# Where the causal masks stand in the score groups of an attention and routed-expert block, on one Trainium2 core

## The chip, the cores and the metric

The kernel runs on one core of one Trainium2 chip. The metric is the device time of one execution in microseconds (us). TensorE is called PE here, its weight loads PEld, VectorE DVE, ScalarE ACT, GpSimd POOL.

## What is computed

The input x has 8 batches of 512 rows and 512 columns. It is normalised to xn, goes through an attention and through a routed expert layer, and the two results are multiplied and added to x:

```
xn  = layernorm(x)
q   = rope(xn @ Wq) (8 heads of 64)      k, v = xn @ Wk, xn @ Wv (2 heads, each for 4 query heads)
out = softmax(where(causal, q k^T / 8, NEG)) @ v
geo = softmax(where(causal, qp[:, None] * kp[None, :], NEG)) @ v     (qp, kp: one number per row and head)
s   = (out + head_scale * (geo - out)) @ Wo
g   = silu(routed expert layer of xn, 2 of 8 experts per row)
x   = x + s * g
```

The part around the change is the two score matrices of each of the 8 x 8 = 64 heads (batch and head together are numbered g = 0 to 63) and their causal masks.

## The kernel before

Every engine has its own program, written out by hand, and semaphores between them. After a preparation (weights split in high and low parts, the sparse weights of the expert layer), a loop over g runs from -6 to 63 (`step(g)` on PE and ACT, `heads_step(g)` on DVE, a loop on POOL). Step g computes the scores of head g + 1, turns the weights of head g round and multiplies those of head g - 1 with the values. Into the steps the normalisation, projection and rotation of the next batch are woven (tile t: transposed and projected for q in every other step, for the rest in the steps between), and the routing of the rows. Behind the loop come 71 expert tiles (L1020 to L1022) and 32 tiles of the output projection (L1033 to L1035).

A head's rows are four blocks of 128 queries, i = 0 to 3; block i needs the first 128 (i + 1) keys. The rows of a block lie in a PSUM bank of 512 columns. There are three banks for scores, `SG[0]` to `SG[2]`, and six groups take them in turn: s3 (block 3, bank 0), s2 (block 2, bank 1), g3 (block 3 of the second score matrix, the rank-one one, bank 2), s01 (blocks 1 and 0, bank 0), g2 (bank 1), g01 (bank 2). A block of a group is written by

- two products with the parts of the keys, `K1` and `K2` (L797, L798, 32-bit operands), or one product with `KG` (L812) in the rank-one groups,
- and one product of the identity with the mask in bf16, `identb` and `maskN` (L799, L814), which adds -1e30 above the diagonal of the block's last 128 columns.

```
pe.matmul(bank[:, at_:end], q, K1[:, v, 0:end - at_], start=True, stop=False)
pe.matmul(bank[:, at_:end], q, K2[:, v, 0:end - at_], start=False, stop=False)
last = pe.matmul(bank[:, end - P:end], identb[:], maskN[:], start=False, stop=True)
```

`start=True` overwrites, `start=False` adds to what stands there. The last mask of a group raises `sc_full` (s groups) or `gs_full` (rank-one groups).

The order on PE in a step: `values(g-1, 3)` (L836, 64 columns each), s2, g3, `values(g-1, 2)`, s01, `weight_rows(g, 0)` (L711 into `cb`, transposes), `q_rows(g+2)` (L711 into `work`), `values(g-1, 1)` and `(g-1, 0)`, g2, `weight_rows(g, 1)`, transposes of the batch work, g01, `weight_rows(g, 2)`, s3 of head g + 2, and the projections (L728 to L730). g3 waits for `kg_made`, the row of `KG` that POOL makes (L619); POOL makes it two heads ahead, but in the steps with g mod 8 = 3 eight scatters of `pair_d` (L660) stand before the next one.

DVE takes a row maximum of each s block (`row_max`, L1380, waits for `sc_full`), in the order: `inverse_sums(g)` (L1386), maximum of block 3, `ratios(g)`, `combine(g, 3)` (L1399), maximum of block 2, in the steps with g mod 8 = 4 `geo_columns` (L1338 to L1357), `combine(g, 2)`, maxima of blocks 1 and 0, `combine(g, 1)`, `combine(g, 0)`.

ACT takes the exponentials (`exp_scores`, L1110, waits for the maximum; `exp_rank_one`, L1121, waits for `gs_full`) and copies what PE transposed: exp of s3, of s2, of g3, `take_weights(g, 0)` (L1129, `CTS`), copies of the projection (L1067, L1074 to L1076), exp of blocks 1 and 0, the copy to `QT` (L1094), exp of g2, `take_weights(g, 1)`, the copy to `XTH` (L1058) in every other step, exp of g01, `take_weights(g, 2)`. A group's bank is free for PE when the exponentials of it are done. PE's projection for q waits for `XTL` (DVE L1304), which waits for `XTH`.

Of the kernel before, what the change touches and what calls it, by code (L numbers as in the profile page):

```python
# [14 lines left out]
P = 128  # L15
# [26 lines left out]
BANK = {"s3": 0, "s2": 1, "g3": 2, "s01": 0, "g2": 1, "g01": 2}  # L42
# [5 lines left out]
def batch_at(g, r):  # L48
    n = (g - r) // H + 1
    return n if (g - r) % H == 0 and 1 <= n < B else None  # L50
# [39 lines left out]
def route_at(g):  # L90
    return g // H if g >= 0 and g % H == 1 else None
# [12 lines left out]
def build(nc, x, Wq, Wk, Wv, Wo, head_scales, gate_w, ffn_W, atoms, expert_atom_weights, importance,  # L104
# [11 lines left out]
    with ExitStack() as ctx:  # L116
        def sem(name):
            return ctx.enter_context(nc.semaphore(name))

        def psum(name, shape, dt=F32):  # L120
            return ctx.enter_context(nc.psum_tensor(name, shape, dt))

        def keep(name, shape, dt=F32):
            return ctx.enter_context(nc.sbuf_tensor(name, shape, dt))
# [3 lines left out]
        identb = keep("identb", [P, P], BF16)  # L128
# [44 lines left out]
        SG = [psum(f"sg{k}", [P, 512]) for k in range(3)]  # L173
# [7 lines left out]
        def sb(name, shape, dt=F32):  # L181
            return attn.enter_context(nc.sbuf_tensor(name, shape, dt))
# [76 lines left out]
        maskN = sb("maskN", [P, P], BF16)  # L259
# [32 lines left out]
        QG = [sb(f"QG{k}", [GROWS, T], F32R) for k in range(2)]  # L292
        KG = [*(sb(f"KG{k}", [GROWS, T], F32R) for k in range(2)), KG2]
        gw = KRX[1][0:E, :]
        QT = [sb(f"QT{k}", [P, T], F32R) for k in range(2)]
        K1 = sb("K1", [P, KVH, T], F32R)
        K2 = sb("K2", [P, KVH, T], F32R)
# [78 lines left out]
        sc_full = sem("sc_full")  # L376
        gs_full = sem("gs_full")
# [61 lines left out]
        def work_emptied(eng, name):  # L439

            eng.wait_ge(work_free[WHERE[name] % 2], WHERE[name] // 2 + 2)
# [4 lines left out]
        def wbank(name):  # L446
            return work[WHERE[name] % 2]
# [261 lines left out]
        def _(pe):  # L709
# [65 lines left out]
            def emptied_scores(g, group):  # L775

                if group in ("s3", "s2", "g3"):
                    done = (g - 1) * 8 + EXPS[{"s3": "s01", "s2": "g2", "g3": "g01"}[group]]
                else:
                    done = g * 8 + EXPS[{"s01": "s3", "g2": "s2", "g01": "g3"}[group]]  # L780
                if done > 0:
                    pe.wait_ge(l_made, done)

            def scores(g, group):
                n, h = g // H, g % H
                v = h // REP
                if group == "s3":
                    work_emptied(pe, ("qt", g))
                    if h % REP == 0:
                        work_emptied(pe, ("kh", n, v))  # L790
                        work_emptied(pe, ("kl", n, v))
                emptied_scores(g, group)
                bank = SG[BANK[group]]
                for i, at_ in {"s3": ((3, 0),), "s2": ((2, 0),), "s01": ((1, 0), (0, 2 * P))}[group]:
                    end = at_ + P * (i + 1)
                    q = QT[g % 2][:, i * P:(i + 1) * P]
                    pe.matmul(bank[:, at_:end], q, K1[:, v, 0:end - at_], start=True, stop=False)  # L797
                    pe.matmul(bank[:, at_:end], q, K2[:, v, 0:end - at_], start=False, stop=False)  # L798
                    last = pe.matmul(bank[:, end - P:end], identb[:], maskN[:], start=False, stop=True)  # L799
                last.then_inc(sc_full, 1)  # L800

            def rank_one(g, group):
                n, h = g // H, g % H
                if group == "g3":
                    pe.wait_ge(kg_made, g + 1)
                    if h == 0:
                        work_emptied(pe, ("tq", n))
                emptied_scores(g, group)
                bank = SG[BANK[group]]
                for i, at_ in {"g3": ((3, 0),), "g2": ((2, 0),), "g01": ((1, 0), (0, 2 * P))}[group]:  # L810
                    end = at_ + P * (i + 1)
                    pe.matmul(bank[:, at_:end], QG[n % 2][:, i * P:(i + 1) * P], KG[g % 3][:, 0:end - at_],  # L812
                              start=True, stop=False)
                    last = pe.matmul(bank[:, end - P:end], identb[:], maskN[:], start=False, stop=True)  # L814
                last.then_inc(gs_full, 1)

            def weight_rows(g, k):

                pe.wait_ge(c_made, g * NI + (1, 2, 4)[k])
                u = g * 3 + k  # L820
                if u >= 2:
                    pe.wait_ge(ct_made, u - 1)
                at_ = (OFF[3], OFF[2], OFF[1])[k]
                for j in range((4, 3, 3)[k]):
                    last = tr(CB[u % 2][:, j * P:(j + 1) * P], PT[g % 2][:, at_ + j * P:at_ + (j + 1) * P])
                last.then_inc(ct_full, 1)

            def values(g, i):

                n, h = g // H, g % H  # L830
                if i == NI - 1 and g > 0:
                    pe.wait_ge(ao_made, g)
                pe.wait_ge(ct_made, g * 3 + {3: 1, 2: 2, 1: 3, 0: 3}[i])
                for j in range(i + 1):
                    o = OFF[i] + j * P
                    last = pe.matmul(O[:, i, :], CTS[:, g % 2, o:o + P], V[:, n % 3, j, h // REP, :],  # L836
                                     start=j == 0, stop=j == i)
                if i == 0:
                    last.then_inc(o_full, 1)
# [24 lines left out]
            def step(g):  # L864

                ahead, now, behind = 0 <= g < NG - 1, g >= 0, g > 0
                if behind:
                    values(g - 1, 3)
                if ahead:
                    scores(g + 1, "s2")  # L870
                    rank_one(g + 1, "g3")
                if behind:
                    values(g - 1, 2)
                if ahead:
                    scores(g + 1, "s01")
                if now:
                    weight_rows(g, 0)
                if 0 <= g < NG - 2:
                    q_rows(g + 2)
                if behind:  # L880
                    values(g - 1, 1)
                    values(g - 1, 0)
                if ahead:
                    rank_one(g + 1, "g2")
                if now:
                    weight_rows(g, 1)
                for v, r in ((0, R_K0), (1, R_K1)):
                    n = batch_at(g, r)
                    if n is not None:
                        k_rows(n, v)  # L890
                n = batch_at(g, R_GEO)
                if n is not None:
                    geo_rows(n)
                if route_at(g) is not None:
                    route_counts(route_at(g))
                t = tile_at(g, R_XT)
                if t is not None:
                    transpose_x(t)
                if ahead:
                    rank_one(g + 1, "g01")  # L900
                if now:
                    weight_rows(g, 2)
                if -1 <= g < NG - 2:
                    scores(g + 2, "s3")
                if t is not None:
                    project_q(t)
                t = tile_at(g, R_PB)
                if t is not None:
                    project_rest(t)
                n = batch_at(g, R_MAX)  # L910
                if n is not None:
                    geo_maxima(n)
                if g == NG - 2:
                    list_rows()
# [9 lines left out]
            for k in range(NC):  # L924
                last = tr(SG[2][:, 64 + k * E:64 + (k + 1) * E], gw[:, k * P:(k + 1) * P], E)
# [12 lines left out]
            for n in range(NSC):  # L938
                last = pe.transpose(SG[0][:, n * E:(n + 1) * E], imp_sb[:, n * P:(n + 1) * P], ident[A:A + E, A:A + E])
            last.then_inc(pre["pe"], 1)  # L940
            for n in range(NSC):
                last = pe.matmul(SG[1][:, n * E:(n + 1) * E], at_sb[:, n * P:(n + 1) * P], awT[:],
                                 start=True, stop=True)
# [6 lines left out]
            for n in range(NSC):  # L950
                m, o = n // (NSC // 2), n % (NSC // 2) * E * J4
                for a in range(3):
                    last = pe.matmul(SG[m][:, o:o + E * J4], EQ[:, n * P:(n + 1) * P], UPX[:, n, a, :],
                                     start=a == 0, stop=a == 2)
# [6 lines left out]
            for n in range(NSC):  # L961
                last = pe.matmul(SG[1][:, n:n + 1], EQB[:, n * P:(n + 1) * P], ones_row[:, 0:1], start=True, stop=True)
# [3 lines left out]
            for k in range(NC):  # L966
                work_wait(pe, work_free, ("w", k))
                for r in range(NC):
                    last = tr(wbank(("w", k))[:, r * P:(r + 1) * P], WF[:, r, k * P:(k + 1) * P])
# [9 lines left out]
            scores(0, "s3")  # L979
            scores(0, "s2")  # L980
            rank_one(0, "g3")
            scores(0, "s01")
            rank_one(0, "g2")
            rank_one(0, "g01")
# [819 lines left out]
```

## Time and profile before

| | us |
|---|---|
| median of 3 executions | 1123.98 (1122.18 to 1126.5) |
| the profiled execution | 1126.23 |
| its span | 1124.5 |
| PE busy in it | 1015.7 (90%), 6584 matmuls |
| DVE, ACT, POOL busy | 721.2, 607.1, 462.3 |

The profiled execution is 2.25 us above the median and 1.73 us longer than its span. In the chain of work that ended last PE holds 50%, DVE 12%, POOL 11%, ACT 11%, DMA 9%. The loop over the heads ends at about 750 us of the span; from 800 us on PE is busy without a gap in the expert tiles. A step of the loop takes 7.1 to 16.3 us, and the eight steps of a batch 85.7 us (353.5 to 439.2 us of the span).

### The profile page before, as it was taken

The page shows a single profiled execution, that of the slowest core. Times are in us where ns is not written, and L with a number is a line of the kernel's source. Part 1 is how long each engine was busy: PE and PEld are TensorE (multiplying, and loading weights), DVE is VectorE, ACT ScalarE, POOL GpSimd, SP SyncE. Part 2 cuts the span into 40 slices and gives each one's busy share as a digit, 9 for nine tenths or more (in the row PEclk, how much of TensorE's full clock was granted, in tenths as well). Part 3 has the DMA queues.
Part 4 walks back from the last instruction along what each step waited for, and adds up shares of the span by engine and source line. Part 5 has one row for each costly group of instructions (what it writes and reads, how often), then busy time and mean ns, then how long its engine had stood idle before and what let it go on. Part 6 is the DMA issues. An engine that isn't in the chain of part 4 may idle for free.

```text
span 1124.5 us, 19544 instructions
## 1 busy us (share of the span) xinstructions
PE 1015.7 (90%) x6584; PEld 855.8 (76%) x6584; DVE 721.2 (64%) x1689; ACT 607.1 (54%) x1732; POOL 462.3 (41%) x411
## 2 busy tenths in 40 slices
PE   3877989989989989989989989888999999999997
PEld 2856877877877877877877878777788888887776
DVE  3685767767766766775775775757544444445778
ACT  2143877887766766767767678756111211113332
POOL 3051261261374474464474352334222222206664
PEclk9788999999999999999999989968999999999999
DMA  8101241252221231220121110537544454448997
GB/s 266 64 1 57 85 86 75 99 91 75 59 40 22 59 40 21 58 41 22 45 54 13 30 20 21 224 106 244 160 161 158 159 160 161 158 141 288 402 401 283
DMA packets 66462, 130.72 MB, mean 116 GB/s; under 512 B 14174, under 2 KB 23582, under 8 KB 65656
## 3 DMA queue, kind: packets, MB, share of 16 engines
q1 hardware_dynamic: 48608, 93.41, 25.4%
q0 software_dynamic: 17760, 36.07, 11.8%
q8 instruction: 57, 0.93, 0.4%
q14 instruction: 37, 0.30, 0.1%
HBM read 76.40 MB, written 53.04 MB: 115 GB/s over the span
## 4 chain that ended last, share of the span: by engine, by line
PE 50%; DVE 12%; POOL 11%; ACT 11%; DMA 9%; issue 7%; SPq 0%; DVEq 0%; POOLq 0%; ACTq 0%
PE O L836 7%; DMA out<-FO 5%; POOL pair_d L660 5%; PE sg L1021 5%; PE sg L1022 4%; PE sg L1020 4%; PE work L711 4%; PE work L728 3%; PE cb L711 3%; PE sg L797 3%; PE work L729 3%; PE work L730 3%; ACT PT L1110 3%; PE sg L798 2%; POOL KG L619 2%
## 5 line engine op out<-in xcount | busy, mean ns | idle before, releaser
L619 POOL TENSOR_SCALAR KG<-KRX,onehot 24x512 fp32r<-24x512 f32 x64 | 101.7, 1589 | 317.9 <-DVE PT L1399 317.5
L1110 ACT ACTIVATE PT<-sg,NM 128x512 f32<-128x512 f32 (+3 forms) x256 | 135.2, 539 | 133.0 <-DVE NM L1380 133.0
L836 PE MATMUL O<-V,CTS 128*128 128x64 f32 x1280 | 178.3, 282 | 0.0
L836 PEld LDWEIGHTS O<-V,CTS 128*128 128x128 f32 x1280 | 171.5, 203 | 2.3
L1380 DVE TENSOR_REDUCE NM<-sg 128x1 f32<-128x512 f32 (+3 forms) x256 | 116.1, 474 | 56.2 <-PE sg L799 54.9
L1121 ACT ACTIVATE GT<-sg,NMG 128x512 f32<-128x512 f32 (+3 forms) x256 | 137.0, 549 | 11.5 <-PE sg L814 11.2
L692 POOL DMA_INDIRECT XG<-xn_d,TLI x71 | 73.4, 1033 | 168.4 <-PE work L711 82.4
L1399 DVE SCALAR_TENSOR_TENSOR PT<-GT,RR,PT 128x512 f32<-128x512 f32 (+3 forms) x256 | 135.1, 549 | 2.3
L1129 ACT ACTIVATE CTS<-cb 128x384 f32<-128x384 f32 (+1 forms) x192 | 105.4, 549 | 27.0 <-PE cb L711 26.9
L797 PE MATMUL sg<-K,QT 128*128 128x512 f32 (+3 forms) x256 | 103.2, 404 | 8.6 <-ACT PT L1110 6.1
L728 PE MATMUL work<-WXH,XTH 128*128 128x512 f32 (+1 forms) x256 | 95.9, 375 | 15.5 <-DVE XTL L1304 15.5
L711 PE MATMUL cb<-ident,PT 128*128 128x128 f32 x640 | 108.4, 287 | 0.0
L812 PE MATMUL sg<-KG,QG 72*128 72x512 f32 (+3 forms) x256 | 95.4, 402 | 12.6 <-POOL KG L619 12.5
L1020 PE MATMUL sg<-DPH,XGTH 128*128 x216 | 90.8, 420 | 6.9 <-DVE XGTL L1709 3.8
L703 POOL DMA_INDIRECT FY<-y_d,posi x64 | 67.8, 1059 | 58.1 <-DMA y_d<-YG 28.0
L1716 DVE TENSOR_SCALAR YG<-sg,GL 128x512 f32<-128x512 f32 x54 | 40.5, 750 | 78.8 <-PE sg L1022 76.6
L1021 PE MATMUL sg<-DPL,XGTH 128*128 x216 | 90.4, 418 | 0.0
L729 PE MATMUL work<-WXL,XTH 128*128 128x512 f32 (+1 forms) x256 | 90.3, 353 | 0.0
L730 PE MATMUL work<-WXH,XTL 128*128 128x512 f32 (+1 forms) x256 | 89.8, 351 | 0.0
L1022 PE MATMUL sg<-DPH,XGTL 128*128 x216 | 86.9, 402 | 0.0
L798 PE MATMUL sg<-K,QT 128*128 128x512 f32 (+3 forms) x256 | 84.3, 329 | 0.0
L1242 ACT ACTIVATE XGTH<-work 128x512 fp32r<-128x512 f32 x52 | 30.6, 593 | 97.8 <-PE work L711 97.8
(247 smaller groups left out, 2454.3 us busy)
## 6 DMA issues: line engine op xcount, KB each, us to landing
y_d<-YG SPq DMA_DIRECT2D x71, 256.0 KB, 2.0
xn_d<-XN SPq DMA_DIRECT2D x32, 256.0 KB, 2.0
upd_d<-DP SPq DMA_DIRECT2D x16, 512.0 KB, 2.7
DP<-upd_d SPq DMA_DIRECT2D x4, 2048.0 KB, 10.7
FX<-in_L_attn_x SPq DMA_DIRECT2D x32, 256.0 KB, 8.2
out<-FO SPq DMA_DIRECT2D x32, 256.0 KB, 7.6
X<-in_L_attn_x SPq DMA_DIRECT2D x28, 256.0 KB, 3.3
ao_d<-DP SPq DMA_DIRECT2D x14, 512.0 KB, 5.4
```

Of the source, the lines that this page charges most:

```text
L619: pool.tensor_scalar(KG[g % 3][0:24, :], KRX[n % 2][0:24, :], onehot[0:24, h:h + 1], None, ALU.mult) \
L711: return pe.transpose(dst, src, ident[0:rows, 0:rows])
L728: pe.matmul(dst, XTH[i][:, c, :], WXH[:, c, cols], start=c == 0, stop=False)
L729: pe.matmul(dst, XTH[i][:, c, :], WXL[:, c, cols], start=False, stop=False)
L797: pe.matmul(bank[:, at_:end], q, K1[:, v, 0:end - at_], start=True, stop=False)
L836: last = pe.matmul(O[:, i, :], CTS[:, g % 2, o:o + P], V[:, n % 3, j, h // REP, :], start=j == 0, stop=j == i)
L1020: pe.matmul(dst, XGTH[k][:, c, :], hi, start=c == 0, stop=False)
L1021: pe.matmul(dst, XGTH[k][:, c, :], lo, start=False, stop=False)
L1022: last = pe.matmul(dst, XGTL[k][:, c, :], hi, start=False, stop=c == NC - 1)
L1110: act.activation(PT[g % 2][:, OFF[i]:OFF[i] + w], SG[bank][:, at_:at_ + w], ACT.Exp, bias=NM[:, g % 2, i:i + 1], accum_out=LS[:, g % 2, 0, ...
L1121: act.activation(GT[:, g % 2, OFF[i]:OFF[i] + w], SG[bank][:, at_:at_ + w], ACT.Exp, bias=NMG[:, n % 2, i, h:h + 1], accum_out=LS[:, g % 2 ...
L1399: dve.scalar_tensor_tensor(PT[g % 2][:, cols], GT[:, g % 2, cols], RR[:, g % 2, i:i + 1], PT[g % 2][:, cols], ALU.mult, ALU.add).then_inc( ...
```

## The change

Two groups lose their own mask at their end and get it later: the mask of s2 and the mask of g3 are issued one after the other behind the product of g3 (`middle_masks`). In s01 and g01, which hold blocks 1 and 0 in one bank, the mask of block 1 is followed at once by the mask of block 0, which is now the first writer of its 128 columns (`start=True`), and block 0's products are added to it. s3 and g2 stay as they are. The number of matmuls and their sizes stay the same.

```
-                for i, at_ in {"s3": ((3, 0),), "s2": ((2, 0),), "s01": ((1, 0), (0, 2 * P))}[group]:
-                    ...
-                    last = pe.matmul(bank[:, end - P:end], identb[:], maskN[:], start=False, stop=True)
-                last.then_inc(sc_full, 1)
+                if group != "s01":
+                    products({"s3": 3, "s2": 2}[group], 0, True)
+                    if group == "s3":
+                        mask(group, 3, 0, False).then_inc(sc_full, 1)
+                else:
+                    products(1, 0, True)
+                    mask(group, 1, 0, False)
+                    mask(group, 0, 2 * P, True)
+                    products(0, 2 * P, False).then_inc(sc_full, 1)
+
+            def mask(group, i, at_, first):
+                end = at_ + P * (i + 1)
+                return pe.matmul(SG[BANK[group]][:, end - P:end], identb[:], maskN[:], start=first, stop=not first)
+
+            def middle_masks():
+                mask("s2", 2, 0, False).then_inc(sc_full, 1)
+                mask("g3", 3, 0, False).then_inc(gs_full, 1)
...
+                if group != "g01":
+                    products({"g3": 3, "g2": 2}[group], 0, True)
+                    if group == "g2":
+                        mask(group, 2, 0, False).then_inc(gs_full, 1)
+                else:
+                    products(1, 0, True)
+                    mask(group, 1, 0, False)
+                    mask(group, 0, 2 * P, True)
+                    products(0, 2 * P, False).then_inc(gs_full, 1)
...
                     scores(g + 1, "s2")
                     rank_one(g + 1, "g3")
+                    middle_masks()
```

On PE, from the values of block 3 to the transposes of `weight_rows(g, 0)`, a step reads so before (L797, L798 and L812 are the products, L799 and L814 the masks):

```order
L836 MATMUL O<-V,CTS 128x64 x3
L797 MATMUL sg<-K,QT 128x384 [waits l_made]
L798 MATMUL sg<-K,QT 128x384
L799 MATMUL sg<-maskN,identb 128x128
L812 MATMUL sg<-KG,QG 128x512 [waits l_made,kg_made]
L814 MATMUL sg<-maskN,identb 128x128
L836 MATMUL O<-V,CTS 128x64 [waits ct_made]
L836 MATMUL O<-V,CTS 128x64 x2
L797 MATMUL sg<-K,QT 128x256 [waits l_made]
L798 MATMUL sg<-K,QT 128x256
L799 MATMUL sg<-maskN,identb 128x128
L797 MATMUL sg<-K,QT 128x128
```

and so in the changed kernel (L798, L799 and L832 are the products, L814 every mask, L864 the values):

```order
L864 MATMUL O<-V,CTS 128x64 x3
L798 MATMUL sg<-K,QT 128x384 [waits l_made]
L799 MATMUL sg<-K,QT 128x384
L832 MATMUL sg<-KG,QG 128x512 [waits l_made,kg_made]
L814 MATMUL sg<-maskN,identb 128x128 x2
L864 MATMUL O<-V,CTS 128x64 [waits ct_made]
L864 MATMUL O<-V,CTS 128x64 x2
L798 MATMUL sg<-K,QT 128x256 [waits l_made]
L799 MATMUL sg<-K,QT 128x256
L814 MATMUL sg<-maskN,identb 128x128 x2
L798 MATMUL sg<-K,QT 128x128
L799 MATMUL sg<-K,QT 128x128
```

The mask of s2 has moved behind the product of g3 and behind that product's wait for `kg_made`; in s01 the mask of block 0 has moved ahead of block 0's two products.

## Rows read from the trace of the kernel before

**Rows 1.** Busy time by stretch: us, PE, PEld, DVE, ACT, POOL, PE clock, DMA
```profile
110.00:680.00 570.00, 520.37 (x3893) 448.85 (x3892) 396.71 (x1108) 422.91 (x1323) 271.40 (x220) 0.97 0.22 51
```
**Rows 2.** Timeline of PE, step of g = 25: start us, us, instruction
```profile
373.96 0.34 PE L798 MATMUL sg<-K,QT 128*128 128x384 f32 x1
374.14 0.23 PE L799 MATMUL sg<-maskN,identb 128*128 128x128 bf16 x1
374.18 0.48 PE L812 MATMUL sg<-KG,QG 72*128 72x512 f32 x1
374.50 0.23 PE L814 MATMUL sg<-maskN,identb 128*128 128x128 bf16 x1
374.57 0.83 PE L836 MATMUL O<-V,CTS 128*128 128x64 f32 x6
...
375.54 0.23 PE L799 MATMUL sg<-maskN,identb 128*128 128x128 bf16 x1
375.58 0.30 PE L797 MATMUL sg<-K,QT 128*128 128x128 f32 x1
375.72 0.28 PE L798 MATMUL sg<-K,QT 128*128 128x128 f32 x1
375.84 0.23 PE L799 MATMUL sg<-maskN,identb 128*128 128x128 bf16 x1
375.91 0.61 PE L711 MATMUL cb<-ident,PT 128*128 128x128 f32 x4
```
**Rows 3.** The same view, 512-column products with no mask between them
```profile
381.39 0.40 PE L729 MATMUL work<-WXL,XTH 128*128 128x512 f32 x1
381.63 0.39 PE L730 MATMUL work<-WXH,XTL 128*128 128x512 f32 x1
```
**Rows 4.** The same view, a run of bf16 matmuls with 8 columns each
```profile
378.04 0.17 PE L850 MATMUL work<-CSB,before 128*128 128x8 bf16 x1
...
378.30 0.24 PE L852 MATMUL work<-CSB,ones_row 128*128 128x8 bf16 x4
```
**Rows 5.** Timeline of DVE, the same step
```profile
374.41 0.56 DVE L1380 TENSOR_REDUCE NM<-sg 128x1 f32<-128x384 f32 x1 [0.27 <-PE sg L799]
...
376.11 0.62 DVE L1380 TENSOR_REDUCE NM<-sg 128x1 f32<-128x256 f32 x2 [0.62 <-PE sg L799]
```
**Rows 6.** Timeline of ACT, the same step
```profile
375.00 0.58 ACT L1110 ACTIVATE PT<-sg,NM 128x384 f32<-128x384 f32 x1 [0.60 <-DVE NM L1380]
...
375.57 0.68 ACT L1121 ACTIVATE GT<-sg,NMG 128x512 f32<-128x512 f32 x1
...
376.56 0.60 ACT L1129 ACTIVATE CTS<-cb 128x512 f32<-128x512 f32 x1 [0.21 <-PE cb L711]
```
**Rows 7.** Waits from 110 to 680 us: total us, times, longest
```profile
ACT CTS L1129 <- PE cb L711: 18.2, 47, 2.5
...
PE sg L812 <- POOL KG L619: 12.5, 7, 2.5
PE work L728 <- DVE XTL L1304: 10.8, 23, 1.2
PE work L711 <- ACT QT L1094: 9.5, 19, 0.7
```
**Rows 8.** Timeline of ACT, then of PE, step of g = 36 (with geo_columns)
```profile
493.78 0.47 ACT L1110 ACTIVATE PT<-sg,NM 128x256 f32<-128x256 f32 x1 [0.20 <-DVE NM L1380]
...
495.24 0.61 PE L711 MATMUL work<-ident,TQ 128*24 128x128 f32 x4 [0.66 <-ACT QT L1094]
```
**Rows 9.** Timeline of POOL, then of PE and ACT, steps of g = 35 to 37
```profile
482.52 1.56 POOL L619 TENSOR_SCALAR KG<-KRX,onehot 24x512 fp32r<-24x512 f32 x1 [4.89 <-DVE PT L1399]
...
502.46 0.50 PE L812 MATMUL sg<-KG,QG 72*128 72x512 f32 x1 [2.53 <-POOL KG L619]
...
505.47 0.60 ACT L1129 ACTIVATE CTS<-cb 128x512 f32<-128x512 f32 x1 [1.62 <-PE cb L711]
```
**Rows 10.** Timeline of ACT, a late step without batch work
```profile
699.03 0.59 ACT L1129 ACTIVATE CTS<-cb 128x512 f32<-128x512 f32 x1
```

More of the change, by code:

```diff
@@ L793, in scores, with products @@
                 bank = SG[BANK[group]]
-                for i, at_ in {"s3": ((3, 0),), "s2": ((2, 0),), "s01": ((1, 0), (0, 2 * P))}[group]:
+                def products(i, at_, first):
                     end = at_ + P * (i + 1)
                     q = QT[g % 2][:, i * P:(i + 1) * P]
-                    pe.matmul(bank[:, at_:end], q, K1[:, v, 0:end - at_], start=True, stop=False)
-                    pe.matmul(bank[:, at_:end], q, K2[:, v, 0:end - at_], start=False, stop=False)
-                    last = pe.matmul(bank[:, end - P:end], identb[:], maskN[:], start=False, stop=True)
-                last.then_inc(sc_full, 1)
+                    pe.matmul(bank[:, at_:end], q, K1[:, v, 0:end - at_], start=first, stop=False)
+                    return pe.matmul(bank[:, at_:end], q, K2[:, v, 0:end - at_], start=False, stop=not first)
+                if group != "s01":
[13 more added lines that the diff above has]
+                mask("g3", 3, 0, False).then_inc(gs_full, 1)
             def rank_one(g, group):
@@ L809, in rank_one, with products @@
                 bank = SG[BANK[group]]
-                for i, at_ in {"g3": ((3, 0),), "g2": ((2, 0),), "g01": ((1, 0), (0, 2 * P))}[group]:
+                def products(i, at_, first):
                     end = at_ + P * (i + 1)
[L812 to L815, printed above, removed]
+                    return pe.matmul(bank[:, at_:end], QG[n % 2][:, i * P:(i + 1) * P], KG[g % 3][:, 0:end - at_],
+                                     start=first, stop=not first)
+                if group != "g01":
[7 more added lines that the diff above has]
+                    products(0, 2 * P, False).then_inc(gs_full, 1)
             def weight_rows(g, k):
@@ L981, in _ @@
             rank_one(0, "g3")
+            middle_masks()
             scores(0, "s01")
```

## The prediction

> **What bounds the kernel now.** I read four views. The busy time by stretch comes first: between 110 and 680 us PE is busy 520 of 570 us [rows 1], so PE is the fullest engine, but not full. The change touches only this loop; the expert tiles behind it keep their time. The timeline of one step shows what a mask costs PE and who takes each group's result [rows 2 to 6]. The waits then show where PE stands still: 12.5 us for `KG` from POOL, 10.8 us for `XTL`, 9.5 us for the copy to `QT` on ACT [rows 7]. The last two hang on one chain: PE turns the weights round into `cb`, ACT's first copy to `CTS` takes them, and from there ACT runs its list back to back up to `QT` and `XTH`, on which PE waits again. In 47 of the 53 steps of that stretch this copy waited for PE [rows 7]. So the ring of a step goes through PE up to `cb`, then through ACT. PE's savings count only as far as that copy starts earlier.
>
> **What a mask costs PE.** In the step of g = 25 the last s2 product starts at 373.96, its mask at 374.14, the g3 product at 374.18, that one's mask at 374.50 [rows 2]. The 512-column product holds PE 0.32 us from start to start behind a mask, against 0.24 us behind another product [rows 3]. A mask between two products so costs 0.04 + 0.08 = 0.12 us. Its own 128 columns are a quarter of 0.233 us, 0.058 us (estimate from the 512-column pace, 0.23 to 0.24). The rest is the load of the next 32-bit weights, which begins with the mask and isn't covered by so short a matmul: 64-column products, which are bound by that load, follow each other every (0.83 - 0.28) / 5 = 0.11 us [rows 2]. bf16 weights load faster: matmuls of 8 columns in bf16 follow every (0.24 - 0.17) / 3 = 0.025 us [rows 4].
>
> **s2 and g3.** One of the two masks now has a mask behind it, whose load is covered, and costs its columns, 0.06 instead of 0.12 us: PE saves 0.065 us. Bounds: nothing, if a mask costs 0.12 us wherever it stands; 0.10 us, if it costs 0.025 us as the small ones do. I take 0.065, since 128 columns must still stream.
>
> **s01 and g01.** The first of the two masks saves the same 0.06 us. But block 0's last product, 128 columns, used to be followed by a bf16 mask, and is now followed by transposes with 32-bit weights, so that the load is exposed behind it. Before: 0.04 + 0.14 + 0.12 + 0.07 = 0.37 us from the first mask to the transposes [rows 2]. After: 0.06 for the first mask, 0.04 + 0.14 for the second and the first product, 0.11 for the last product and the load that it doesn't cover, 0.35. Each of the two groups saves 0.02 us, and in the worst case nothing, in the best 0.06. Writing first or adding are the same matmul and count as equal.
>
> Sum on PE: 0.065 + 0.02 + 0.02 = 0.105 us in a step, over 64 heads 6.7 us, of which 0.085 us lie ahead of `cb`.
>
> **The later release of s2.** The mask of s2 now comes behind the g3 product, 0.235 us later (its pace behind a product [rows 3]). DVE's maximum of block 2 waits for it today: 0.27 us idle at 374.41 [rows 5]. So it starts 0.235 us later, and with it ACT's exp of s2, which waits 0.60 us for it today, and exp of g3 right behind that [rows 6]. On DVE the delay dies: the maxima of blocks 1 and 0 find it idle for 0.62 us [rows 5]. On ACT it meets the ring: the copy to `CTS` at 376.56 waits 0.21 us for PE [rows 6]. Instructions that follow without a wait start 0.10 us ahead of the modelled end, so ACT has 0.31 us of room. Of these 0.235 are used: the copy can start at most 0.31 - 0.235 = 0.07 us earlier, though PE offers 0.085. I take 0.065 us for such a step. What g01 saves lies beside ACT's list and is waited out in front of `QT` or `XTL`.
>
> **The steps that differ.** (a) g mod 8 = 5: the g3 product waits for `KG`, 7 times, 2.53 us at 502.46 [rows 9]. POOL's work for it runs from 482.52 almost without a gap, through eight scatters, so what the steps between save or lose is swallowed there. In this step s2's maximum, 0.56 us, and its exp, 0.58, no longer run during the wait: exp of g3 starts about 1.2 us later than it did. `CTS` waits 1.62 us for PE there [rows 9], 1.72 with the overlap, so it holds. PE now has two masks behind the late product: + 0.06 us, less 0.02 from s01, a loss of 0.04 us. (b) g mod 8 = 4: `geo_columns` stands between the maxima and leaves DVE no gap, so the delay (about 0.2 us) reaches exp of block 1, which waits 0.20 us for DVE, then `QT` and PE's 0.66 us wait for it [rows 8]. It is a loss of some 0.2 us, but the wait for `KG` in the next step swallows it. (c) In the steps where `CTS` follows without a wait (the late ones [rows 10], one in each batch before) the ring lies between DVE and ACT, and PE's saving is worth nothing.
>
> **Sum.** Of the 47 steps in which `CTS` waits for PE, 7 are (a) and 7 are (b). The 33 left give 33 x 0.065 = 2.1 us, the (a) steps take back 7 x 0.04 = 0.3. Net: 1.8 us less. Against the profiled execution's 1126.23 us that makes 1124.4. It lay 2.25 us above the median, so for the median of 1123.98 it makes **1122.2 us**, -0.16%. A measurement of this kernel can tell about 0.5% (5.6 us) from no change.
>
> **What a page says of the second mask.** No row shows two bf16 matmuls of 128 columns in a row; my 0.06 us is an estimate. The Trainium skill, "TensorE: Matmul & The Clock Gate", section "Back-to-back issue gap", gives about 81 ns for each matmul of 128 columns in a real stream of loads and matmuls. By it the pair would save 0.12 - 0.08 = 0.04 us, s01 and g01 nothing, and the sum would be 33 x 0.04 - 7 x 0.08 = 0.8 us, 1123.2 us in all. The 0.11 us between 64-column products says that what stands behind a matmul decides, not its own columns, so I stay with the row.
>
> **The rivals.**
>
> *The pairing saves nothing* (chance 0.20). Every mask keeps its 0.12 us wherever it stands. Then PE is as fast as before, the later s2 fits into the 0.31 us of room, and only the (a) steps pay 7 x 0.12 = 0.8 us: 1124.8 us. For it: no row shows a pair. Against it: bf16 loads every 0.025 us [rows 4].
>
> *PE's whole saving counts* (chance 0.16). If ACT has more room than its waits tell, because its instructions in front of `CTS` shrink together when released late, or PE is the end of the ring in nearly all steps, 64 x 0.105 = 6.7 us go: 1117.3 us, -0.6%. For it: PE is busy 91% of the stretch [rows 1]. Against it: waits for ACT's work stand in almost every step [rows 7].
>
> *The late s2 makes ACT the last, slower* (chance 0.08). This is decided at one point, the copy to `CTS`: as soon as s2 is released more than 0.31 us later than today, each further 0.01 us costs 0.01 us in each of the 33 steps. If the two masks only start when the g3 product has left the array (0.48 us in the rows [rows 2], not 0.235), the copy comes 0.17 us later: 33 x 0.17 = 5.6 us, and 7 x 0.25 = 1.7 in the (a) steps, 1131.3 us, +0.65%. Against it: a mask behind its own product starts 0.18 us after the product's start, with no drain between [rows 2].
>
> **Chances and range.** Forecast 0.56, nothing saved 0.20, all saved 0.16, slower 0.08. The forecast and the case of nothing saved lie within 0.5%: 0.76. Faster by over 0.5%: 0.16. Slower: 0.08. The range reaches down to the case of all saved, 1117.3, and up to 1127.0: no saving and s2 0.36 us late (a product that keeps its 0.32 us, and 0.04 for the mask) costs 33 x 0.05 = 1.7 us above 1124.8, and half a microsecond is left for the spread of the median.
>
> **What would show it.** In the profile after, the g3 product should take 0.23 to 0.24 us from start to start, the first mask of a pair 0.055 to 0.06. DVE's maximum of block 2 should start about 0.235 us later against the last s2 product. ACT's exp of s2 should wait longer than now, and its copy to `CTS` less than 0.21 us, near 0.05 or not at all. The waits for `QT`, `XTL` and `KG` should grow by what PE saves. The stretch of the loop should shrink by about 2 us, the expert tiles by nothing. I am wrong if `CTS` comes without any wait and the steps are longer (the third rival), or if the loop shrinks by over 5 us (the second). If a mask in front of another takes 0.12 us, the first rival is right.

## The result, and the profile after

The change makes the kernel faster, by more than forecast. The changed kernel takes 1116.11 us (median of 13, 1110.79 to 1122.79), the kernel before in the same comparison 1122.28 us (median of 13, 1117.64 to 1126.68). The ratio is 0.9938, with a 95% interval from 0.9917 to 0.9959: 7 us less by the ratio, 6.2 by the medians, where the forecast was 1.8 us less. The predicted time was 1122.2 us, its range ended at 1117.3.

| | before, us | after, us |
|---|---|---|
| the profiled execution | 1126.23 | 1116.98 |
| its span | 1124.5 | 1115.2 |
| PE busy | 1015.7 | 997.4 |
| POOL busy | 462.3 | 454.9 |
| from head 8's maximum of block 3 to head 56's | 505.46 | 498.47 |

The last line is the best measure of the loop: six whole batches, from DVE's maximum of s3 of g = 8 to that of g = 56. A second profile of each kernel, taken later, gives 503.22 and 498.88. The changed loop is shorter by 4.3 us (second profiles) to 7.0 us (first profiles) over six batches. The two profiled spans differ by 9.3 us, and some 4 of these are not the change's: in the profile of before PE runs at half clock (0.50 granted, 1.2 GHz) without a break from 729.3 to 742.9 us, and the last step takes 11.52 us, in the profile after 7.40 us. In the second profiles it is the other way round: 7.31 us in the kernel before, 11.55 in the changed one.

The loop has such stretches too, of some 3.4 us each. From 110 to 680 us PE stands at half clock for some 31 us in the first profile of before, 17 in its second, 14 in the first of the changed kernel and 17 in its second (estimates from the granted clock of single microseconds). So a part of the 7.0 us, and of the 18.3 us that PE is less busy, is the clock's: the last of the six batches has a step of 12.08 us in the first profile of before, with PE at half clock around it, and of 10.67 in the second.

The busy time by stretch of the changed kernel, for [rows 1]:

```profile
110.00:680.00 570.00, 515.19 (x3936) 447.21 (x3936) 403.78 (x1120) 421.83 (x1331) 266.85 (x222) 0.99 0.20 51
```

The same 570 us hold a little more of the program now, the mean granted clock is 0.99 in place of 0.97, and POOL is busy 4.6 us less in them, though the change touches nothing on POOL. That is the first sign of where the time went.

**PE's groups.** The timeline of PE in the step of g = 25 after the change, for [rows 2]:

```profile
374.11 0.34 PE L799 MATMUL sg<-K,QT 128*128 128x384 f32 x1
374.28 0.40 PE L832 MATMUL sg<-KG,QG 72*128 72x512 f32 x1
374.52 0.29 PE L814 MATMUL sg<-maskN,identb 128*128 128x128 bf16 x2
374.65 0.83 PE L864 MATMUL O<-V,CTS 128*128 128x64 f32 x6
...
375.62 0.28 PE L814 MATMUL sg<-maskN,identb 128*128 128x128 bf16 x2
375.71 0.30 PE L798 MATMUL sg<-K,QT 128*128 128x128 f32 x1
375.85 0.28 PE L799 MATMUL sg<-K,QT 128*128 128x128 f32 x1
375.97 0.62 PE L711 MATMUL cb<-ident,PT 128*128 128x128 f32 x4
```

The g3 product takes 0.24 us from start to start, and the pair of masks 0.13 us. From the last s2 product to the values there are 0.54 us, against 0.61 before: 0.07 us less, as worked out. From the first mask of s01 to the transposes there are 0.35 us, against 0.37, and up to the second transposes (L711 into `work`) 0.81 against 0.82. Over the steps of the loop the medians are 0.35 and 0.37 us, then 0.81 in both kernels; in g01 0.24 and 0.26 us to the transposes, and 0.51 in both to the product behind them.

**DVE and ACT.** The timelines of DVE, then of ACT, the same step, for [rows 5] and [rows 6]:

```profile
374.79 0.56 DVE L1410 TENSOR_REDUCE NM<-sg 128x1 f32<-128x384 f32 x1 [0.51 <-PE sg L814]
...
376.17 0.62 DVE L1410 TENSOR_REDUCE NM<-sg 128x1 f32<-128x256 f32 x2 [0.29 <-PE sg L799]
```

```profile
375.39 0.58 ACT L1140 ACTIVATE PT<-sg,NM 128x384 f32<-128x384 f32 x1 [0.84 <-DVE NM L1410]
...
375.96 0.68 ACT L1151 ACTIVATE GT<-sg,NMG 128x512 f32<-128x512 f32 x1
...
376.63 0.60 ACT L1159 ACTIVATE CTS<-cb 128x512 f32<-128x512 f32 x1
```

DVE waits 0.51 us for s2 instead of 0.27, which is the 0.24 us of the g3 product. The delay dies on DVE by the maxima of blocks 1 and 0 (idle 0.29 us in place of 0.62). On ACT exp of s2 waits 0.84 us in place of 0.60, and the copy to `CTS` comes without a wait.

**The waits.** From 110 to 680 us, in the changed kernel (total us, times, longest), for [rows 7]:

```profile
PE work L711 <- ACT QT L1124: 12.7, 20, 1.0
...
PE work L711 <- POOL DP L591: 12.0, 7, 1.8
...
PE work L728 <- DVE XTL L1334: 11.5, 22, 1.2
...
PE sg L832 <- POOL KG L619: 6.2, 5, 1.9
...
ACT CTS L1159 <- PE cb L711: 0.2, 1, 0.2
```

ACT's wait for `cb` is gone, 18.2 us in 47 steps before. ACT has become the last link there, and the steps have hardly changed: 11.44 and 11.36 us, 8.06 and 8.01, 11.19 and 11.12, 11.03 and 11.04 (before and after, from maximum to maximum of block 3). That is 0.05 us in the mean, and a step with `geo_columns` went from 9.06 to 9.40 us. The big move is in a line that should not have moved: PE's wait for `KG` fell from 12.5 to 6.2 us. A step with that wait took 16.25, 16.34 and 16.67 us in three batches, and now takes 15.22, 15.08 and 14.98.

The step behind it seems to give half of it back (10.57 to 11.06 us, 10.58 to 11.20). That hangs on the clock. One of PE's half-clock stretches stands in both kernels near this wait. The views of the busy time by stretch, before and then after (the clock is the third number from the end):

```profile
504.00:508.00 4.00, 4.00 (x24) 3.90 (x24) 1.28 (x4) 2.45 (x10) 2.12 (x3) 0.57 0.37 8
```

```profile
507.00:511.00 4.00, 3.92 (x19) 3.31 (x20) 1.65 (x3) 2.49 (x7) 2.88 (x3) 0.57 0.10 3
```

Before, it follows the wait for `KG`, and PE then hardly waits for `DP` from POOL (0.19 to 0.78 us); after, it follows the wait for `DP` (1.80 us) and lengthens both steps. The batch ahead of these three has no such stretch in the changed kernel: 14.61 and 10.50 us, against 16.15 and 10.59 before.

**POOL's way from one `KG` to the next.** The timelines of POOL, then of DVE, in the kernel before; the batch is that of [rows 9], whose `KG` at 482.52 begins the way:

```profile
494.35 1.02 POOL L660 DMA_INDIRECT pair_d<-prow,posb  x1 [0.30 <-issue]
495.67 0.96 POOL L660 DMA_INDIRECT pair_d<-prow,posb  x1 [0.30 <-issue]
496.94 1.67 POOL L660 DMA_INDIRECT pair_d<-prow,posb  x1 [0.31 <-issue]
498.91 1.47 POOL L660 DMA_INDIRECT pair_d<-prow,posb  x1 [0.30 <-issue]
500.42 1.99 POOL L619 TENSOR_SCALAR KG<-KRX,onehot 24x512 fp32r<-24x512 f32 x1
```

```profile
496.62 1.22 DVE L1362 TENSOR_TENSOR_SCAN CMX<-KRX 16x512 f32<-16x512 f32 x1
...
498.79 0.75 DVE L1399 SCALAR_TENSOR_TENSOR PT<-GT,RR,PT 128x512 f32<-128x512 f32 x1
```

And the same two views of the changed kernel, whose way begins with the `KG` at 481.98:

```profile
495.06 0.96 POOL L660 DMA_INDIRECT pair_d<-prow,posb  x1 [0.30 <-issue]
496.33 0.95 POOL L660 DMA_INDIRECT pair_d<-prow,posb  x1 [0.30 <-issue]
497.59 0.96 POOL L660 DMA_INDIRECT pair_d<-prow,posb  x1 [0.31 <-issue]
498.58 2.10 POOL L619 TENSOR_SCALAR KG<-KRX,onehot 24x512 fp32r<-24x512 f32 x1
```

```profile
496.42 1.22 DVE L1392 TENSOR_TENSOR_SCAN CMX<-KRX 16x512 f32<-16x512 f32 x1
...
498.59 0.75 DVE L1429 SCALAR_TENSOR_TENSOR PT<-GT,RR,PT 128x512 f32<-128x512 f32 x1
```

Before, DVE's scan of `geo_extremes` starts 0.32 us ahead of the seventh scatter. The scatter takes 1.67 us instead of 0.96 and the eighth, pushed behind the start of `combine(g, 3)`, 1.47. After, the scan starts 0.09 us behind the seventh scatter: both scatters take 0.95 and 0.96 us. Counted from the earlier `KG`, the scan comes at 14.10 us before and at 14.44 after, while the seventh scatter comes at 14.42 and 14.35: the late s2 has shifted DVE by 0.34 us and POOL by 0.07 the other way. The way from `KG` to `KG`, from start to start, is 17.90 us before and 16.62 after in four batches, 16.1 and 15.35 in two. In those two the scatter that the scan holds is the eighth, 1.67 us before and 0.96 after. In the seventh batch with scatters in the loop the way is 14.86 us in both kernels.

Of the 0.34 us, 0.20 are the later maximum of block 2 (1.48 and 1.68 us behind the maximum of block 3) and some 0.11 come behind it, in `geo_columns`. There DVE is held by POOL, the other way round. The timelines of POOL and of DVE in the changed kernel:

```profile
491.09 0.96 POOL L660 DMA_INDIRECT pair_d<-prow,posb  x1 [0.30 <-issue]
```

```profile
491.61 0.17 DVE L1380 CAST TK<-TK 128x32 fp32r<-128x32 f32 x1
491.69 0.34 DVE L1381 CAST TQ<-QN 128x32 fp32r<-128x32 f32 x1
```

The second conversion takes 0.34 us instead of 0.17 and ends at 492.03, the scatter at 492.05. Before, the hold falls on another instruction (L1353, 0.39 us, 492.58 against 492.59) and the next ones don't start later for it.

One row gives it for the whole stretch: all 56 scatters by line, 110 to 680 us, in the kernel before and then in the changed one (busy us, mean ns of one).

```profile
L660 POOL DMA_INDIRECT pair_d<-prow,posb x56 | 65.3, 1167 | 16.7 <-issue 16.7
```

```profile
L660 POOL DMA_INDIRECT pair_d<-prow,posb x56 | 58.7, 1047 | 16.7 <-issue 16.7
```

### The profile page after: what moved, and what is told of

Same layout as the page of the kernel before. It is cut to its first block, busy times and chain, and to the rows that moved or that the text cites. A ratio compares the mean times of both kernels' runs of the same rounds, so it can differ in the third digit from the quotient of the medians.

```text
span 1115.2 us, 19544 instructions
## 1 busy us (share of the span) xinstructions
PE 997.4 (89%) x6584; PEld 842.0 (76%) x6584; DVE 722.4 (65%) x1689; ACT 602.9 (54%) x1732; POOL 454.9 (41%) x411
## 4 chain that ended last, share of the span: by engine, by line
PE 46%; ACT 15%; DVE 14%; DMA 11%; POOL 8%; issue 6%; SPq 0%; DVEq 0%; POOLq 0%; ACTq 0%
DMA out<-FO 5%; PE O L864 5%; PE sg L1051 5%; ACT PT L1140 5%; PE sg L1050 4%; PE sg L1052 4%; PE work L728 4%; PE work L711 4%; ACT GT L1151 4%; POOL pair_d L660 3%; DVE NM L1410 3%; PE work L729 3%; PE work L730 3%; PE sg L798 2%; PE cb L711 2%
## 5 line engine op out<-in xcount | busy, mean ns | idle before, releaser
L864 PE MATMUL O<-V,CTS 128*128 128x64 f32 x1280 | 170.5, 273 | 0.0
L864 PEld LDWEIGHTS O<-V,CTS 128*128 128x128 f32 x1280 | 162.4, 194 | 2.3
L798 PE MATMUL sg<-K,QT 128*128 128x512 f32 (+3 forms) x256 | 102.8, 401 | 8.8 <-ACT PT L1140 6.7
L711 PE MATMUL cb<-ident,PT 128*128 128x128 f32 x640 | 107.3, 283 | 0.2 <-DVE PT L1429 0.2
L832 PE MATMUL sg<-KG,QG 72*128 72x512 f32 (+3 forms) x256 | 93.6, 380 | 7.0 <-POOL KG L619 6.7
L814 PE MATMUL sg<-maskN,identb 128*128 128x128 bf16 x512 | 85.4, 228 | 0.0
L1334 DVE TENSOR_TENSOR XTL<-work,XTH 128x512 fp32r<-128x512 f32 x32 | 22.1, 692 | 96.3 <-ACT XTH L1088 96.2
## 6 DMA issues: line engine op xcount, KB each, us to landing
DP<-upd_d SPq DMA_DIRECT2D x4, 2048.0 KB, 10.5
```

Source lines behind the costliest of these rows:

```text
L711: return pe.transpose(dst, src, ident[0:rows, 0:rows])
```

## The experiments

Ratios are to the kernel before in the same comparison, with 95% intervals. Two theories stood against each other at first. One: PE's shorter groups bring the gain (the second rival of the prediction). Two: the later release of s2 brings it, since it moves DVE against POOL.

### Parts of the change, and the release alone

`mid` makes only the pair of s2 and g3, `ends` only the new order in s01 and g01:

```
 mid:   if group != "s2": (its mask and sc_full), if group != "g3": (its mask and gs_full)
+       pe.matmul(SG[1][:, 2 * P:3 * P], identb[:], maskN[:], start=False, stop=True).then_inc(sc_full, 1)
+       pe.matmul(SG[2][:, 3 * P:4 * P], identb[:], maskN[:], start=False, stop=True).then_inc(gs_full, 1)
 ends:  s01 and g01 as in the change, s2 and g3 with their own masks
```

> Only the masks of s2 and g3 stand side by side; s01 and g01 are as before. Theory R (ring and POOL): PE saves 0.07 us a step here, ACT's list lets about 0.04 of it through (1 to 2 us in all), and the rest of the gain comes from POOL: s2's later release shifts DVE's instructions against the scatters of pair_d, and POOL's way from one KG to the next in the steps with scatters falls from 17.9 to 16.6 us in four batches, as in the changed kernel. So this one part gives all of the change: ratio 0.993 to 0.996. Theory P (PE's saving counts whole): 64 x 0.07 = 4.5 us, ratio 0.996, and POOL's way is of no weight.

> Only s01 and g01 have the second mask as first writer behind the first; s2 and g3 are as before. In the trace of the changed kernel the matmuls from the first mask to the second transpose take 0.483 us, in that of before 0.480, so both theories expect no change: ratio 0.998 to 1.002, POOL's way at 17.9 us. My recorded 0.02 us in each group would be 1.3 us, 0.999.

`late` keeps every matmul of the kernel before in its place, and only tells DVE later that s2 is done:

```
-                last.then_inc(sc_full, 1)
+                if group != "s2":
+                    last.then_inc(sc_full, 1)
...
+                    product = pe.matmul(bank[:, at_:end], QG[n % 2][:, i * P:(i + 1) * P], KG[g % 3][:, 0:end - at_],
+                                        start=True, stop=False)
+                    if group == "g3":
+                        product.then_inc(sc_full, 1)
```

> The order and number of the matmuls are those of before; only sc_full for s2 is raised by the g3 product instead of by s2's own mask, so DVE's maximum of block 2 starts 0.2 to 0.3 us later. PE saves nothing. Theory R: POOL's way still falls from 17.9 to 16.6 us, and the kernel gets faster by 1 to 5 us, ratio 0.995 to 0.999. Theory P: nothing is saved and ACT is later: ratio 1.000 to 1.003.

`before_again` is the kernel before once more, for a second profile.

> The kernel before once more, for a second trace: how much of what differs between the two traces, the half-clock stretches near 660 to 680 and 730 to 743 us above all, comes back. If the clock's stretches are chance, they stand elsewhere or are missing here; POOL's way of 17.9 us in four batches should come back exactly in both theories.

| | ratio | median, us | way KG to KG, us | 56 scatters, us | PE waits for KG, us |
|---|---|---|---|---|---|
| mid | 0.9933 [0.9909, 0.9957] | 1117.92 | 16.62 | 58.7 | 6.2 |
| ends | 1.0000 [0.9977, 1.0023] | 1125.02 | 17.90 | 65.4 | 12.5 |
| late | 0.9933 [0.9909, 0.9958] | 1117.20 | 16.63 | 58.7 | 5.8 |
| before_again | one execution | 1121.92 | 17.90 | 65.4 | 12.1 |

`ends` is worth nothing: its 0.02 us ahead of the transposes, of which nothing is left behind them, can't be seen in the time. `mid` has the whole gain. So has `late`, in which PE saves nothing and its order is that of before. The first theory falls. The waits of PE in `late`:

```profile
PE sg L813 <- POOL KG L619: 5.8, 5, 1.7
```

The timelines of POOL and of DVE in `late`, whose way begins at 477.07, show the same order as in the changed kernel: the seventh scatter (491.45) 0.08 us ahead of the scan.

```profile
490.19 0.96 POOL L660 DMA_INDIRECT pair_d<-prow,posb  x1 [0.30 <-issue]
491.45 0.95 POOL L660 DMA_INDIRECT pair_d<-prow,posb  x1 [0.30 <-issue]
492.71 0.96 POOL L660 DMA_INDIRECT pair_d<-prow,posb  x1 [0.30 <-issue]
493.70 2.10 POOL L619 TENSOR_SCALAR KG<-KRX,onehot 24x512 fp32r<-24x512 f32 x1
```

```profile
491.53 1.22 DVE L1365 TENSOR_TENSOR_SCAN CMX<-KRX 16x512 f32<-16x512 f32 x1
```

### Moving only the scan, or only the scatters

If the order of the two starts decides, it must be possible to move it without any of the change, and to undo it in the changed kernel. `scan_later` puts two small memsets ahead of the scan in the kernel before, `after_pool_later` one ahead of the scatters in the changed kernel:

```
 scan_later
+                    dve.memset(spare[:, 0:128], 0.0)
+                    dve.memset(spare[:, 128:256], 0.0)
                     geo_extremes(n)
 after_pool_later (spare: 64 columns)
+                pool.memset(spare[:], 0.0)
                 for i in range(NI):
```

> Before, with two small memsets on DVE (some 0.4 us) ahead of the scan of KRX in the steps of g mod 8 = 4, and nothing else: PE's order and s2's release are those of before. Theory POOL (a scatter of pair_d that POOL begins while DVE's scan runs is held until its end): the seventh scatter now begins just before the scan, as in the changed kernel, POOL's way between the two KG falls from 17.9 to 16.6 to 17.2 us, and the kernel gets faster by 2 to 7 us (ratio 0.994 to 0.998), although DVE does more. Theory P or any that needs PE's or s2's part: no gain, 1.000 to 1.003.

> The changed kernel, with one small memset on POOL (some 0.15 us) ahead of the eight scatters. Theory POOL: the seventh scatter, which began 0.09 us ahead of the scan, begins behind the scan's start again and is held; POOL's way grows from 16.6 to 17.5 to 18.0 us, by far more than the memset, and most of the gain is lost: 0.998 to 1.001 against before. Theory P: PE's part is untouched, 0.994 to 0.995.

Both moved too little. In `scan_later` the scan moved by 0.17 us only, and was still ahead. The timelines of DVE, then of POOL:

```profile
499.02 1.22 DVE L1363 TENSOR_TENSOR_SCAN CMX<-KRX 16x512 f32<-16x512 f32 x1
```

```profile
499.17 1.84 POOL L661 DMA_INDIRECT pair_d<-prow,posb  x1 [0.30 <-issue]
```

The seventh scatter took 1.84 us, 0.17 more than 1.67: it ends 0.77 us behind the end of the scan in both, wherever it began. The way became 18.06 us, PE's wait for `KG` 13.2 us, and the time rose: 1.0035 [1.0008, 1.0061], 1127.98 us. The direction fits the order of the two starts, but the way explains only some 1 us of the rise of 4 (0.16 us in each of six batches); the rest wasn't taken apart. `after_pool_later` moved the scatters by 0.04 us, and the order stayed (14.39 us for the scatter, 14.47 for the scan): way 16.65 us, 0.9948 [0.9923, 0.9974], 1118.50 us. It tells nothing.

`scan_past` and `after_pool_past` repeat them with larger pieces, a row maximum over 512 columns on DVE (0.68 us) and two memsets of 128 columns on POOL:

```
 scan_past
+                    dve.tensor_reduce(spare[:, n:n + 1], rope[:].rearrange("p a i d -> p (a i d)"), axis=AX, op=ALU.max)
                     geo_extremes(n)
 after_pool_past
+                for k in range(2):
+                    pool.memset(spare[:, k * 128:(k + 1) * 128], 0.0)
                 for i in range(NI):
```

> Before, with one row maximum over 512 columns on DVE (some 0.6 us) ahead of the scan in the steps of g mod 8 = 4. The two memsets of scan_later moved the scan by 0.17 us only, from 0.32 to 0.14 us ahead of the seventh scatter, and that scatter grew by the same 0.17. This one should move the scan behind the scatter's start (at about +14.5 against +14.42 us from the earlier KG). Theory POOL: scatter 7 falls from 1.67 to 0.96 us, the way between the KG from 17.9 to about 16.7, and the kernel gets faster by 2 to 7 us (0.994 to 0.998) with nothing of the change in it. Any theory that needs the change's own parts: 1.000 to 1.005.

> The changed kernel, with two memsets on POOL ahead of the scatters, long enough (0.3 to 0.4 us) to put the seventh scatter behind the start of the scan; the one of after_pool_later moved it by only 0.04 us. Theory POOL: scatter 7 is held (1.6 to 1.7 us), the way grows from 16.6 to 17.6 to 18.2 us, the gain shrinks to 0 to 3 us (0.997 to 1.000). Theory P: 0.994 to 0.995.

`scan_past` is the kernel before with more work in it. The timelines of POOL and of DVE, the way begun at 479.21:

```profile
493.65 0.96 POOL L661 DMA_INDIRECT pair_d<-prow,posb  x1 [0.30 <-issue]
494.91 0.96 POOL L661 DMA_INDIRECT pair_d<-prow,posb  x1 [0.30 <-issue]
495.91 1.58 POOL L620 TENSOR_SCALAR KG<-KRX,onehot 24x512 fp32r<-24x512 f32 x1
```

```profile
493.80 1.22 DVE L1363 TENSOR_TENSOR_SCAN CMX<-KRX 16x512 f32<-16x512 f32 x1
```

It takes 1115.20 us, 0.9914 [0.9892, 0.9936], with the way at 16.70 us and the wait for `KG` at 5.3 us. Nothing of the change is in it, and the whole gain is. Here the last `KG` itself takes 1.58 us, against 1.99 before and 2.10 in the changed kernel, so that PE's wait ends earlier still; the way, from start to start, doesn't count that. `after_pool_past` puts the changed kernel's scatters back behind the scan, in four batches of six. The timelines of DVE and of POOL in one of the four:

```profile
495.28 1.22 DVE L1395 TENSOR_TENSOR_SCAN CMX<-KRX 16x512 f32<-16x512 f32 x1
```

```profile
495.60 1.67 POOL L663 DMA_INDIRECT pair_d<-prow,posb  x1 [0.31 <-issue]
497.57 1.46 POOL L663 DMA_INDIRECT pair_d<-prow,posb  x1 [0.30 <-issue]
499.07 1.58 POOL L620 TENSOR_SCALAR KG<-KRX,onehot 24x512 fp32r<-24x512 f32 x1
```

The durations of before are back to the hundredth (1.67 and 1.46), the way is 18.13 us there and 15.33 in the two others, the wait for `KG` 10.5 us. The steps with that wait take 16.00 to 17.41 us in the four batches, where a second profile of the changed kernel (`after_again`, below) has 14.61 to 15.44. The time is 1119.39 us, 0.9961 [0.9936, 0.9985]: 2.9 us above the changed kernel in the mean, with an interval from -1.1 to 6.8 (estimate from the times of the two, taken together), so the time alone doesn't show the loss, the rows do. Its two memsets (0.94 us on POOL) are part of it too: it speaks for the direction and not for the size.

### Taking the scatters off the way

In `split_before` the last four of the eight scatters of a batch stand one step later on POOL, behind the `KG` that PE waits for; `split_after` does the same to the changed kernel, and `split_late` adds the late release of `late` to `split_before`. If POOL's way is what the change shortened, nothing of its gain can be left here, and the late release can only cost.

```
-                for i in range(NI):
+                pairs(b, 0)
+
+            def pairs(b, half):
+
+                for i in range(half * NI // 2, (half + 1) * NI // 2):
...
+                if g >= 0 and g % H == 4:
+                    pairs(g // H, 1)
```

> Before, with the last four of the eight scatters one step later, behind the KG of that step, so that no KG waits behind eight of them. PE's wait for KG (12.5 us) goes. Theory POOL: faster than before by 8 to 15 us, 0.987 to 0.993. If another wait (low(), XTL) takes it over, still 0.993 to 0.997.

> The changed kernel with the same split. Theory POOL: with KG no longer late the change is worth only what ACT's list lets through of PE's 0.07 us a step: 0.001 to 0.003 less than split_before. Theory P: 0.004 less. If s2's later release costs something of its own, no less than split_before or more.

> split_before with s2 released by the g3 product, PE's order as before. In split_after, which has the pairing too, ordinary steps were 0.07 us shorter and the steps of g mod 8 = 4 0.32 us longer than in split_before. If PE's saving gives the 0.07 and the late release the 0.32, this one has only the loss: 0.32 us in seven steps and nothing in the others, 2 to 4 us slower than split_before and 1 to 3 us slower than split_after, ratio to before 0.992 to 0.995.

> The changed kernel once more, beside the others on one chip: 0.993 to 0.995, POOL's way at 16.6 us in four batches and 15.35 in two.

| | ratio | median, us | step with geo_columns, us | step of the KG wait, us |
|---|---|---|---|---|
| split_before | 0.9893 [0.9862, 0.9924] | 1113.83 | 9.29 | 13.18 |
| split_after | 0.9924 [0.9896, 0.9953] | 1117.02 | 9.62 | 13.43 |
| split_late | 0.9934 [0.9909, 0.9959] | 1117.03 | 9.65 | 13.53 to 14.28 |
| after_again | 0.9925 [0.9897, 0.9953] | 1116.63 | 9.41 | 14.61 to 15.44 |

`split_before` has the lowest ratio of the study. Its six batches take 491.04 us, against 505.46 and 503.22 before and 498.47 and 498.88 in the changed kernel. PE no longer waits for `KG`; what it still waits for from POOL is `DP`:

```profile
PE work L717 <- POOL DP L591: 12.4, 7, 1.9
```

With the split in place the change costs some 3 us instead of saving 7: 1117.02 against 1113.83 us in one comparison (3.0 us in the mean, interval 0.6 to 5.5, an estimate from the times of the two), and 493.64 against 491.04 us over the six batches. Most of its ordinary steps are 0.07 to 0.10 us shorter than those of `split_before`, its step with `geo_columns` is 0.33 us longer and the next one 0.25, where PE waits 2.20 us for `DP` in place of 1.88. `split_late`, which saves nothing on PE, has the ordinary steps of `split_before` (11.44 and 8.08 us) and the same long step (9.65). So in these steps the pair of masks gives the 0.07 us and the later release takes the 0.33. That PE's 0.07 us are worth something in the whole time isn't shown: `split_late` was expected 1 to 3 us above `split_after`, its six batches are longer in the one profile (497.51 us), but the medians are alike (1117.03 and 1117.02 us, ratios 0.9934 and 0.9924).

## Why the prediction was wrong

**The mask pair on PE: right.** It saves 0.07 us in each step (forecast 0.065); the two masks take 0.13 us together.

**s01 and g01: right up to the transposes, and worth nothing.** The forecast was 0.02 us each, and so much earlier the transposes start. What follows them starts no earlier (0.81 and 0.51 us in both kernels), and `ends` gives a ratio of 1.0000. Why the transposes take it back is open.

**The release of s2: right.** It comes 0.24 us later, DVE's wait grows from 0.27 to 0.51 us, and the delay dies there.

**The copy to `CTS`: right in kind.** Its room is used up: the waits fell from 18.2 us in 47 steps (15.6 in 46 in the second profile) to 0.2 us in one. The ordinary steps gained 0.05 us in the mean, between -0.01 and 0.08, where I had taken 0.065. Over 33 steps that makes about 1.6 us instead of 2.1.

**(b), the step with `geo_columns`: too low.** It lost 0.34 us, not 0.2 (0.33 in the split kernels). PE's wait for `QT` there went from 0.66 to 0.99 us. The rows put 0.20 us to the release, as forecast, and some 0.11 to the conversion that POOL's scatter holds in `geo_columns`.

**(a), the `KG` steps: the step that failed.** I had written that POOL's work for `KG` runs "almost without a gap, through eight scatters, so what the steps between save or lose is swallowed there". This took POOL's way to have a fixed length. It has not. The eight scatters are as long as DVE lets them be, and one row of the profile of before said so: the seventh took 1.67 us and the eighth 1.47, where the others took 0.96 to 1.15. Had I asked why, I would have found the scan 0.32 us ahead of one and `combine(g, 3)` 0.12 us ahead of the other. I had also worked out that s2's release moves DVE by 0.235 us in just that step, and priced it as a loss on ACT and PE alone. Two numbers of the same size, 0.32 and 0.24, belonged side by side. By these two alone the order would have stayed, and with it the hold (`scan_later`, shifted by 0.17 us, became slower); it took the 0.11 us more of `geo_columns`. So even the right question would have given a close call, and that the change is faster by 7 us is luck. The way fell by 1.28 us in four batches and 0.76 in two, 6.6 us in all, which is the difference between the scatters' 65.3 and 58.7 us. A part was given back in three batches, where PE's half-clock stretch fell behind its wait for `DP`.

The same paragraph took the 1.62 us that `CTS` waited for PE in this step as room for ACT. There PE was at half clock: its transposes into `cb` took 1.06 us, where they take 0.61 [rows 2]. In the changed kernel they take 0.62 in this step, and `CTS` comes without a wait (503.19).

**The rivals.** The second, that PE's whole saving counts, gave 1117.3 us, close to the measured 1116.11, by chance, and it is wrong: `late` and `scan_past` reach the same time without any saving on PE. A right time is no proof of its mechanism. The third had its sign from the right place: the late release does cost, 0.33 us once in a batch, and with POOL's way shortened beforehand it makes the change a loss. One half of its sign, `CTS` without any wait, came true, but of the ordinary steps none got longer by more than 0.01 us.

## What to carry to other kernels

When an edit moves one engine by a few tenths of a microsecond against another, look for instructions of the same kind with two durations, and for what the other engine began just ahead of the long ones: there a shift decides by order, not by size. An engine whose work runs without a gap is no fixed delay as long as its instructions can be held by others. And an edit whose gain comes from such an order should be undone piece by piece: here a direct cure of the POOL stretch (four scatters moved) shortens the six batches by more than the change does, and turns the change into a loss.

## What the runs showed of the hardware

An indirect DMA that POOL issues takes 0.96 us by itself, and is held by a DVE instruction with two inputs in SBUF that began ahead of it. The scan (16 partitions, 512 columns, 1.22 us) and `combine` (0.75 us) both do it. By how much depends on the starts: begun 0.32 us behind the scan the scatter took 1.67 us, begun 0.15 us behind it 1.84, so that it ended 0.77 us behind the scan both times; begun 0.08 to 0.15 us ahead of it 0.95 or 0.96, and the scan then kept its 1.22 us. An instruction with one input in SBUF doesn't hold it: 36 scatters of the fourteen traces began during a BATCH_NORM_STATS2 (128 x 512, 0.69 us) and took 0.95 or 0.96 us. The other way round, a scatter that is some way on holds DVE's small conversions in `geo_columns` (128 x 32): in the changed kernel those that began up to 0.52 us into it kept their 0.17 or 0.18 us, and the first that began 0.54 us in or later took 0.34 to 0.40 us and ended within 0.02 us of the scatter, in all six batches from 150 to 600 us.

The Trainium skill, "SBUF — State Buffer", section "SBUF: two separate sides", describes a port pair that DVE and GpSimd share as an exclusive lock: the one that starts first keeps it for its whole instruction, and the other is blocked. The trace agrees in that the order of the two starts decides and in that the scatter's end follows the scan's, 0.77 us behind it. The page limits the case of two SBUF inputs to GpSimd instructions that read SBUF; here the instructions that are held are DMAs issued from POOL. That the scan isn't held when it comes second is seen in the rows, and whether the scatter had done its part by then is not.

The half-clock stretch of 13.6 us near 730 us comes and goes between executions of one kernel: it is in one of the two profiles of the kernel before and in one of the two of the changed kernel, and costs some 4 us in the last step. So do the stretches of 3.4 us in the loop. The same batch of the changed kernel takes 15.22 and 11.06 us for two steps with one of them, and 14.61 and 10.49 in the second profile without. What sets them off was not tried.
